# Attention outputs packed to 128 rows by DMA, and layer 1 normalised per half inside its attention

## The diff under test

In layer 0, once a quad's output is in `OALL`, four transfers copy the 8 useful rows of each head to their place in `OC` (128 x 2048), where all 16 heads stand in 128 rows. In layer 1 each half is stored to DRAM as before, and its useful rows are fetched into `OC`. For the first 13 halves (`DIRECT`) the sums are fetched as 32 x 64, inverted, stored and fetched again spread over 32 rows; for the last 3 they are fetched spread and inverted there, 32 x 512. A multiply on VectorE then normalises the half in place. `normalise` is gone, and the output product is one matmul per 512 tokens with the unpadded weights.

```diff
 attention_l0, sync:
+                def keep(it):
+                    b, q = it // NQUAD, it % NQUAD
+                    sp.wait_ge(out_read, it + 1)
+                    for j in range(HQ):
+                        rows = slice((q * HQ + j) * HD, (q * HQ + j + 1) * HD)
+                        sp.dma_start(OC[rows, b * S:(b + 1) * S], OALL[j * HP:j * HP + HD, it, :]).then_inc(kept[b], 16)
+                for it in range(NIT):
...
+                    load(it)
+                    if it >= 2:
+                        keep(it - 2)
+                keep(NIT - 2)
+                keep(NIT - 1)
 add_and_norm, tensor:
-                        pairs = terms(g)
-                        for n, (a, b) in enumerate(pairs):
-                            last = nc.tensor.matmul(first[g][:], a, b, start=(n == 0), stop=(n == len(pairs) - 1))
-                        last.then_inc(delta, 1)
+                        for arrived, count in ready(g):
+                            pe.wait_ge(arrived, count)
+                        nc.tensor.matmul(first[g][:], W[:], grp(OC, g), start=True, stop=True).then_inc(delta, 1)
 attention_l1, sync:
+                def fetch(h):
+                    rows, tok = out_place(h)
+                    sp.wait_ge(out_stored[h % 2], (h // 2 + 1) * 16)
+                    sp.dma_start(OC[rows, tok], heads_of(h)[:, 0:HD, :]).then_inc(out_fetched[h % 2], 16)
+                    if h < DIRECT:
+                        sp.dma_start(SUM[h % 2][:], heads_of(h)[:, HD, :].rearrange("j (k c) -> j k c", c=SC)).then_inc(out_fetched[h % 2], 16)
+                    else:
+                        sp.dma_start(SPREAD[rows, h % 2], heads_of(h)[:, HD:HD + 1, :].to_broadcast([HQ, HD, GW])).then_inc(out_fetched[h % 2], 16)
+                def store_inverse(h):
+                    sp.wait_ge(inverse_done, h + 1)
+                    sp.dma_start(RD[h].rearrange("j (k c) -> (j k) c", c=SC), INV[h % 2][:]).then_inc(inverse_stored[h % 2], 16)
+                def spread_inverse(h):
+                    rows, tok = out_place(h)
+                    sp.wait_ge(inverse_stored[h % 2], (h // 2 + 1) * 16)
+                    sp.dma_start(SPREAD[rows, h % 2], RD[h].unsqueeze(1).to_broadcast([HQ, HD, GW])).then_inc(inverse_spread[h % 2], 16)
...
                     if h:
                         store(h - 1)
+                    if 2 <= h < DIRECT + 2:
+                        fetch(h - 2)
+                    if 3 <= h < DIRECT + 3:
+                        store_inverse(h - 3)
+                    if 4 <= h < DIRECT + 4:
+                        spread_inverse(h - 4)
+                    if h > DIRECT:
+                        fetch(h - 1)
...
+                spread_inverse(DIRECT - 1)
                 store(NHALF - 1)
-                sp.wait_ge(out_stored, NHALF * 16)
+                sp.wait_ge(scaled, NHALF - 2)
+                fetch(NHALF - 1)
 attention_l1, vector:
+                def invert(h):
+                    dve.wait_ge(out_fetched[h % 2], (h // 2 + 1) * 32)
+                    nc.vector.reciprocal(INV[h % 2][:], SUM[h % 2][:]).then_inc(inverse_done, 1)
+                def scale(h):
+                    rows, tok = out_place(h)
+                    if h < DIRECT:
+                        dve.wait_ge(inverse_spread[h % 2], (h // 2 + 1) * 16)
+                    else:
+                        dve.wait_ge(out_fetched[h % 2], (h // 2 + 1) * 32)
+                        nc.vector.reciprocal(SPREAD[rows, h % 2], SPREAD[rows, h % 2]).then_inc(inverse_done, 1)
+                        dve.wait_ge(inverse_done, h + 1)
+                    nc.vector.tensor_tensor(OC[rows, tok], OC[rows, tok], SPREAD[rows, h % 2], ALU.mult).then_inc(scaled, 1)
...
+                    for h in range(DIRECT):
+                        if tiles_until(h + 4) == m:
+                            scale(h)
+                        if tiles_until(h + 2) == m:
+                            invert(h)
                     take_max(m)
...
+                for h in range(DIRECT - 2, NHALF):
+                    scale(h)
+                dve.wait_ge(scaled, NHALF)
-def normalise(nc, OD, OALL, row_of, load_ahead):
...
```

More of the change, by code:

```diff
@@ L203, in pieces, with attention_l0 @@
         a = e
-def attention_l0(nc, x_dram, wv, gamma, QS, KS, QN, KN, OALL):
+def attention_l0(nc, x_dram, wv, gamma, QS, KS, QN, KN, OC, kept, load_ahead):
     NT = len(TILES0)
@@ L220, in attention_l0 @@
         PR = [sb(f"a0_PR{T}", [P, HQ, S], F32) for T in range(NT)]
+        OALL = sb("a0_OALL", [P, NIT, S], F32)
         gam, ng, lo, hi = (sb(f"a0_{n}", [P, H], F32) for n in ("gam", "ng", "lo", "hi"))
@@ L243, in _, with load @@
                 sp.dma_start(gam[:], gamma.partition_broadcast(P)).then_inc(gamma_loaded, 16)
-                def load(b, q, s):
-                    tok, heads = bass.ds(b * S, S), bass.ds(q * HQ, HQ)
+                load_ahead(sp)
+                def load(it):
+                    b, q, s = it // NQUAD, it % NQUAD, it % 2
+                    tok, heads = slice(b * S, (b + 1) * S), slice(q * HQ, (q + 1) * HQ)
                     got = pack_loaded[s]
@@ L254, in load @@
                     sp.dma_start(XB[s][:], x_dram[:, tok]).then_inc(got, 16)
[L255 to L265, removed]
+                    sp.dma_start(WV[s][:], wv[q]).then_inc(got, 16)
+                def keep(it):
[5 more added lines that the diff above has]
+                for it in range(NIT):
+                    if it < 2:
+                        sp.wait_ge(slot_set[it], 4)
+                    else:
+                        sp.wait_ge(ring_read, (it - 1) * STEPS)
+                    load(it)
[3 more added lines that the diff above has]
+                keep(NIT - 1)
             @block.gpsimd
@@ L426, in norm_signals, with add_and_norm @@
     return {n: sem(f"norm_{n}") for n in ("mean", "centred", "squared", "variance", "dev", "inv", "spread", "done",
-                                          "loaded", "delta", "y_ready")}
-def add_and_norm(nc, name, X, Y, consts, signals, turn, terms=None, loads=(), out=None, load_ahead=None):
+                                          "delta", "y_ready")}
+def add_and_norm(nc, name, X, Y, consts, signals, turn, W=None, OC=None, ready=None, out=None, load_ahead=None):
     mean_of = consts["mean_of"]
@@ L448, in add_and_norm @@
             signals[n] for n in ("mean", "centred", "squared", "variance", "dev", "inv", "spread", "done"))
-        if terms:
-            loaded, delta, y_ready = (signals[n] for n in ("loaded", "delta", "y_ready"))
+        if W is not None:
+            delta, y_ready = (signals[n] for n in ("delta", "y_ready"))
             with_terms = turn // 2
@@ L460, in _ @@
             def _(sp):
-                for load in loads:
-                    if load is not None:
-                        sp.dma_start(load[0], load[1]).then_inc(loaded, 16)
                 if load_ahead is not None:
@@ L480, in spread_inverse @@
                     last.then_inc(spread, 1)
-                if terms:
-                    pe.wait_ge(loaded, 16 * (with_terms + 1) * len(loads))
+                if W is not None:
                     for g in range(NG):
-                        pairs = terms(g)
-                        for n, (a, b) in enumerate(pairs):
-                            last = nc.tensor.matmul(first[g][:], a, b, start=(n == 0), stop=(n == len(pairs) - 1))
-                        last.then_inc(delta, 1)
+                        for arrived, count in ready(g):
+                            pe.wait_ge(arrived, count)
+                        nc.tensor.matmul(first[g][:], W[:], grp(OC, g), start=True, stop=True).then_inc(delta, 1)
                 for g in range(NG):
-                    if terms:
+                    if W is not None:
                         pe.wait_ge(y_ready, with_terms * NG + g + 1)
@@ L1039 @@
 MROWS = 32
+DIRECT = NHALF - 3
+SC = GW // HD
 MAX_ORDER = (0, 2, 1, 3)
@@ L1098, in load_k, with attention_l1 @@
                     .then_inc(self.k_loaded[s], 16)
-def attention_l1(nc, t, mp, ones16, QS, KS, OD):
+def attention_l1(nc, t, mp, ones16, QS, KS, OD, RD, OC):
     NT = KB + 1
@@ L1135, in tile_slot, with out_place, tiles_until @@
         return m + sum(tiles_until_turn(h) <= m for h in range(NHALF))
+    def out_place(h):
+        b, q, half = h // 2 // NQUAD, h // 2 % NQUAD, h % 2
+        return slice(q * HQ * HD, (q + 1) * HQ * HD), slice(b * S + half * GW, b * S + (half + 1) * GW)
+    def tiles_until(h):
+        return issued(h * NT + NT - 2)
     def segments(T, half):
@@ L1160, in attention_l1 @@
         OST = [sb(f"a1_OST{s}", [P, GW], F32) for s in range(2)]
+        SPREAD = sb("a1_SPREAD", [P, 2, GW], F32)
+        SUM, INV = ([sb(f"a1_{n}{s}", [HQ * HD, SC], F32) for s in range(2)] for n in ("SUM", "INV"))
         top = [sb(f"a1_top{s}", [P, NTILE], F32) for s in range(2)]
@@ L1168, in attention_l1 @@
         cor_loaded = t["cor_loaded"]
```

(57 more changed lines are left out.)

## The computation

```python
B, S, E, H = 2, 1024, 128, 16      # head width D = 8

def attn_0(q, Wq, Wk, Wv, Wo, gamma):
    ...
    scores = jnp.exp(-gamma[None, :, None, None] * SCALE * dist)
    scores = jnp.where(mask, scores, 0.0)             # mask: key after query
    out = jnp.einsum('bhst,bhtd->bhsd', scores, vh)
    return out.transpose(0, 2, 1, 3).reshape(B, S, H * D) @ Wo

def attn_1(x, W_q, W_k, W_v, W_o, W_down_kv, W_up_k, W_up_v):
    ...
    attn = jax.nn.softmax(scores * decay, axis=-1)
    out = jnp.einsum('bhqk,bhkd->bhqd', attn, v_rec)
    return out.transpose(0, 2, 1, 3).reshape(b, s, d) @ W_o

x = layernorm(x + attn_0(x)); x = layernorm(x + ffn_0(x))
x = layernorm(x + attn_1(x)); x = layernorm(x + ffn_1(x))
```

## The kernel as it stood

| | |
|---|---|
| time, median of 3 | 1563.39 us (1562.93 to 1563.98) |
| the profiled execution | 1561.7 us, span 1559.6 us |
| busy share of the span | PE 86%, DVE 72%, ACT 58%, POOL 30% |
| mean granted TensorE clock | 0.917 |

### One profiled run, no edit

One profiled execution on the slowest core, in us unless ns is written; L12 is line 12 of the kernel. 1 busy time (PEld: TensorE's weight loads), 2 busy tenths in 40 slices (PEclk: granted clock), 3 DMA queues, 4 the chain that ended last, 5 costly groups with the idle time before them and its releaser, 6 DMA issues. The chain is left out here.

```text
span 1559.6 us, 23543 instructions
## 1 busy us (share of the span) xinstructions
PE 1334.3 (86%) x7952; PEld 751.4 (48%) x7952; DVE 1128.4 (72%) x1737; ACT 906.1 (58%) x1496; POOL 474.1 (30%) x986
## 2 busy tenths in 40 slices
PE   4298988619999999999754989999999979999998
PEld 1133333407877778777321222222222225777776
DVE  4366674377999999998547766888888243778885
ACT  3288885105555555555330766787887802767774
POOL 3255453003343343343220233223442301212210
PEclk8599999859999999999855898999999968999999
DMA  5524420015666666663347556665563040022110
GB/s 139 107 56 88 80 61 8 3 41 127 151 150 147 151 155 140 157 148 72 123 96 92 72 128 123 102 106 87 88 98 49 15 157 3 26 97 82 61 49 27
DMA packets 71415, 142.57 MB, mean 91 GB/s; under 512 B 11815, under 2 KB 44648, under 8 KB 64392
## 3 DMA queue, kind: packets, MB, share of 16 engines
q1 hardware_dynamic: 70660, 140.62, 41.3%
q10 hardware_dynamic: 648, 0.59, 0.1%
HBM read 124.20 MB, written 16.71 MB: 90 GB/s over the span
## 5 line engine op out<-in xcount | busy, mean ns | idle before, releaser
L1385 DVE CUSTOM_DVE_ANT_0 a_junk<-a_mring,a_COR 128x1024 bf16<-128x1024 f32 x256 | 304.8, 1222 | 90.0 <-PE a_mring L1286 89.8
L1373 ACT ACTIVATE a_PR<-a_ring 128x512 f32<-128x512 f32 x576 | 300.7, 603 | 118.7 <-PE a_ring L1317 118.6
L1260 POOL TENSOR_SCALAR_AFFINE_SELECT a_PR<-a_PR 128x128 f32<-128x128 f32 x512 | 134.6, 293 | 304.0 <-ACT a_PR L1373 303.8
L803 ACT ACTIVATE e_HH<-e_H 128x512 fp32r<-128x512 f32 x184 | 116.4, 633 | 162.5 <-DVE e_H L851 161.8
L1317 PE MATMUL a_ring<-a_QP,a_KP 74*128 74x512 bf16 (+3 forms) x768 | 181.2, 341 | 13.1 <-issue 5.7
L402 DVE TENSOR_SCALAR a_PR<-a_PR,a_lo,a_hi 128x1024 f32<-128x1024 f32 (+1 forms) x160 | 122.1, 774 | 77.1 <-ACT a_PR L376 74.4
L376 ACT ACTIVATE a_PR<-a_ring,a_ng 128x1024 f32<-128x1024 f32 (+1 forms) x160 | 155.0, 1033 | 13.3 <-PE a_ring L305 12.5
L1336 PE MATMUL a_OUT<-a_PR,a_V 128*9 128x512 f32 (+3 forms) x1536 | 154.7, 500 | 0.0
L822 DVE TENSOR_TENSOR e_HL<-e_H,e_HH 128x512 fp32r<-128x512 f32 x138 | 140.3, 1017 | 13.2
L1317 PEld LDWEIGHTS a_ring<-a_QP,a_KP 74*128 74x128 bf16 x768 | 57.9, 99 | 172.4 <-ACT a_PR L1373 119.6
L1676 DVE TENSOR_TENSOR e_HL<-e_GL,e_HH 128x512 fp32r<-128x512 f32 x144 | 109.2, 763 | 37.6 <-ACT e_HH L1644 34.1
(11 more groups left out here) (232 smaller groups left out, 2344.8 us busy)
## 6 DMA issues: line engine op xcount, KB each, us to landing
e_ROUTE<-routing SPq DMA_DIRECT2D x24, 704.0 KB
a_QP<-q_parts SPq DMA_DIRECT2D x72, 192.0 KB
e_RAW<-in_w_chunks SPq DMA_DIRECT2D x46, 192.0 KB, 7.5
a_QM<-q_parts SPq DMA_DIRECT2D x64, 128.0 KB, 5.4
e_GATE<-gates SPq DMA_DIRECT2D x8, 1024.0 KB, 4.7
e_ROUTE<-routing SPq DMA_DIRECT2D x8, 640.0 KB
a_KP<-k_parts SPq DMA_DIRECT2D x24, 192.0 KB
e_ROUTE<-routing SPq DMA_DIRECT2D x8, 576.0 KB
```

What stands on the lines that cost most here:

```text
L803: nc.scalar.activation(HH[n % NH][:], HT[n % NH][:], ACT.Copy).then_inc(high_done, 1)
L1260: last = nc.gpsimd.affine_select(out=d, in_=d, compare_op=keep, fill=0.0, base=0, pattern=[[step, P]], channel_multiplier=-step)
L1373: nc.scalar.activation(PR[g % NPR][:, j, :], ring[n % NRING][:], ACT.Exp).then_inc(s_read, 1)
L1385: nc.vector.tensor_tensor_reduce(out=junk[:, i % 2, :], in0=mring[k % 2][:], in1=COR[:, c:c + S], scale=1.0, scalar=-3.0e38, op0=ALU.mult, ...
```

## On the chip

| | before | after |
|---|---|---|
| time, median of 3 | 1563.39 us | 1522.26 us (1521.28 to 1533.4) |
| the profiled execution | 1561.7 us, span 1559.6 us | 1521.28 us, span 1519.3 us |
| busy share, PE / DVE / ACT / POOL | 86 / 72 / 58 / 30% | 85 / 75 / 60 / 31% |
| mean granted TensorE clock | 0.917 | 0.920 |

The account below looks back on a forecast made before the run. It took the tails between attention and normalisation, where nothing overlaps, as setting the kernel's end: 1563.4 - 11 (layer 0) - 36.5 (layer 1) + 3 (slower matmuls) + 6 (VectorE) = 1525 us, 8 times in 10 between 1513 and 1536 us.

Parts of the forecast that it names:

- the 3 us allowed for slower matmuls: Both layers: TensorE has idled longer, so 3 us are given back for slower mean matmuls.
- Layer 1's tail: Behind attention 1: spreading and three quarters of the product go, a serial chain stays, ending near 1268.5 us, 36.5 us less.
- four cold products: End of layer 1's chain: four output products at the low clock, 4 x 1.73 = 6.9 us.
- Layer 0's tail: Behind attention 0: packed rows there near 266.5 us, products end near 270 us where they ended at 281.0, 11 us less.
- products of batch 0: Layer 0's tail: they run while the last packing transfers land, so two products of two passes remain.
- Attention 1: Inside attention 1: added VectorE work of about 11 us, half counted as lost, 6 us more.
- VectorE's added work: Attention 1: some 10 multiplies and 12 small reciprocals, about 11 us; TensorE already waits 21.9 us for VectorE there.
- the way to a slower kernel: Sync queue: five more transfers per half delay maxima rows and packs, over 3 us a half, near 1572 us; slower 0.03.

## Review

### Why the prediction was right, and where its terms missed

**The sum.** It forecast 1525 us within 1513 to 1536 and faster with a chance of 0.96; measured were 1522.26 us against 1563.39. The direction and the size stand; several terms were mis-sized and one mechanism was wrong. That the total came within 3 us is in part luck: layer 0 gave 1.7 us less than forecast, while the 3 us allowed for slower matmuls were not needed and attention 1 lost 2 us less, for another reason than forecast.

**The main cause.** The kernel became faster because the tail behind attention 1, where TensorE and VectorE work in turn with nothing beside them, shrank from 66.4 to 29.4 us (last copy out to last multiply of the norm). With the outputs packed but still normalised behind the attention, the tail took 42.6 us: 23.8 of the 37.0 us come from packing alone, which does away with 32 spreading passes (27.64 us of TensorE) and with 24 of the 32 product passes, and adds reciprocals on 128 rows in turn. The other 13.2 us come from doing all but the last half's normalisation inside the attention. The product's share is measured: with its 24 passes put back the tail took 10.2 us more. The spreading's length was in part a matter of the clock: done on 128 rows in place of 32 in the kernel before, the same passes took 16.04 us in place of 27.64.

**Layer 1's tail.** The forecast went down the chain of store, fetch, one reciprocal, one multiply and four cold products, and said that the product would end 36.5 us earlier, counted from the last copy out. It ended 37.6 us earlier (15.9 us behind the copy, where it had been 53.4). The four cold products, 6.9 us in the sum, took 5.53, as the granted clock rose from 0.50 to 1.00 3.7 us after they began. The allowance of 3 us for slower mean matmuls over both layers was not needed: they took 3.60 us before and after in both, the clock being full again when they began.

**Layer 0's tail.** Forecast 11 us less, measured 9.3. The step that failed is that the products of batch 0 would run while the last packing transfers land. The first started at 266.9 us, at the end of the attention's block, where the last work of any engine is the sync engine's last issues (to 266.0 us); all four products then stood in a row, 5.95 us in place of the 3.4 us of two. The start came 3.6 us after the copy, 0.8 sooner than forecast. No run moved the issues, so that they set the start is read from the trace.

**Attention 1.** Forecast 6 us more, because half of VectorE's added work, sized at 11 us, would stall TensorE two buffers deep. This step failed. The added work was some 24 us, and it stalled nothing: TensorE waited 21.9 us for VectorE before and 21.9 after, and with the added small reciprocals and multiplies cut to one column the waits at new quads stayed. Attention 1 became 4.0 us longer all the same, for another reason (6.7 us in a second execution of the same attention). With the whole normalisation, its transfers too, taken out of the attention, these waits vanished, and the distances between halves were those of the kernel before, 23.9 us. So the cost is in the transfers.

TensorE can't begin a quad without its packs (the transfers that bring its keys and queries, the keys last) and without two transfers of 8 KB of maxima rows, which are issued last and land behind the packs: at one quad 7.0 us after their issue in place of 4.5. TensorE waited 0.5 to 1.3 us at each of five new quads, 4.5 us in all; 2.1 us of that had passed when the packs landed, and the rows landed 0.4 to 0.5 us behind the packs. The prediction had this route, but only as the way to a slower kernel, at over 3 us a half. Its fear was sound in kind: with the same transfers issued so that the loads for the maxima slipped to just ahead of the packs, the wait plus the clock that it dropped cost 5.6 to 7.6 us at each of four new quads, and the kernel took 1553.8 us.

The Trainium skill, "DMA: Bandwidth & Descriptors", section "Queues, rings and completion order", says that each DMA engine consumes a queue's descriptors in ring order. The landing times agree with that: the pair of 8 KB transfers landed 1.9 us after its second issue where nothing had been issued for 8 us (kernel before, 1031.7 us), and 4.5, 7.0 or 10.0 us after it where the packs ahead of it were still landing.

**What stays open.** How the 4 us divide between the 2.6 us by which the packs are issued later and the bytes themselves. With the transfers behind the packs the first excesses fell to 0.4, 0.03 and 0.8 us, but the rows then landed 1.6 to 2.3 us behind the packs: at a later quad 8.2 us after their issue, where TensorE waited 2.14 us and the clock fell. Both parts count; the runs don't price them apart. The fixed ends of the chain (two transfers in a row behind the last half) weren't shortened in any run.

### What to carry to other kernels

A stage that lies alone between two others, engines taking turns, pays its full length, and that is where a change of layout earns most: count the passes it saves there one for one, and take the rest in under the stage before. What is moved under a busy stage is cheap for the engine with idle time, but its transfers join a queue: look for the last transfer that something waits for, however small, and ask what will be issued ahead of it. Ready flags per part do nothing where the reader stands behind a block's end.

### What the runs showed of the hardware

**The clock and the rows in use.** In the kernel before, TensorE was busy for 27.64 of 28.0 us with the spreading matmuls, which use 32 rows, and the granted clock stayed at 0.50, the level of 1.2 GHz, throughout; it rose only some 4 us into the 128-row product that followed. Windows of the kernel before (busy us and count by engine; clock; DMA share; GB/s):

```profile
1260.00:1289.00 29.00, 27.64 (x33) 10.49 (x33) 13.95 (x17) 0.00 (x0) 0.00 (x0) 0.50 0.38 145
1289.00:1293.20 4.20, 4.20 (x5) 1.81 (x6) 0.00 (x0) 0.00 (x0) 0.00 (x0) 0.50 0.01 2
1293.40:1305.00 11.60, 11.60 (x29) 5.14 (x28) 2.07 (x3) 0.00 (x0) 0.00 (x0) 1.00 0.00 0
```

With the same passes on 128 rows (the sums loaded four times over, the selecting weights at a quarter) the clock was full 4.2 us in, and they took 16.04 us. The Trainium skill, "TensorE: Matmul & The Clock Gate", section "Why this matters for your kernels", states that one matmul on 32 rows takes as long as one on 128. At an equal clock the trace agrees: a spreading pass on 32 rows and a product pass on 128 took 0.86 us each at half clock; but the clock was not equal for long.

**A short wait can cost more than itself, and its length alone doesn't tell.** In the changed kernel waits of 0.5 to 1.3 us at a new quad left the clock full. In the run with VectorE's added work cut to one column, a wait of 1.33 us was followed by 3.4 us at half clock. In the run with layer 1's output product issued four times over, a wait of 1.62 us was followed by 3.4 us at half clock, and one of 1.81 us left it full. In the run with the normalisation's transfers issued behind the packs, the clock fell at the end of a wait of 2.14 us (1152.1 us) and was full again at 1162.3, and that half and the next lost 6.2 us. The waits of 1.33 and of 1.62 us, each with the window behind it (columns as above):

```profile
1205.15 0.81 PE L1376 MATMUL a_ring<-a_QP,a_KP 74*128 74x512 bf16 x3 [1.33 <-DMA a_KP<-k_parts]
1206.70:1210.00 3.30, 3.30 (x26) 1.14 (x20) 2.00 (x4) 1.96 (x5) 1.25 (x5) 0.50 0.00 0
```

```profile
1201.95 0.82 PE L1378 MATMUL a_ring<-a_QP,a_KP 74*128 74x512 bf16 x3 [1.62 <-DMA a_KP<-k_parts]
1202.70:1206.00 3.30, 3.30 (x26) 0.92 (x26) 2.38 (x4) 1.79 (x4) 1.17 (x4) 0.50 0.02 5
```
